# Last chains in PSUM banks of their own, adjacency kept from the convolution, a new order, and 41 matmuls that nobody reads

## What was changed

The convolution stage copies each turned adjacency from PSUM to a new SBUF tile on ScalarE, and VectorE in both stages reads that tile; the last stage neither loads nor turns the adjacency. The freed first bank of "maxima" takes the degrees of the first four batches. The chains of batches 0 and 1 stay in "turned", that of batch 2 goes to maxima bank 0 and that of batch 3 to maxima bank 1. The weight sums and gates of the last batch go to scores bank 0. All four engines' queues of the last stage have a new order, and TensorE's holds 41 added matmuls of 128x512 whose outcome is not read. Core of the diff:

```diff
+            def keep_adj(b):
+                act.wait_ge(s["adj_psum"], b + 1)
+                act.activation(c["adjT"][:, b, :], p_adj[:, :], ACT.Copy).then_inc(s["adj_kept"], 1)
...
                 bring_in(n, n % 2)
                 messages(n, n % 2)
+                keep_adj(n)
...
             def turn_adj(b, q):
-                after(pe, s["aT_ready"], b)
+                after(pe, s["adj_kept"], b)
...
-    adj = sb("adj", [P, 2, J, N])
...
-    p_adj, p_qk = p_m[:, 0, :], p_m[:, 1, :]
+    p_qk = p_m[:, 1, :]
...
+    CHAIN_BANKS = (p_f[:, :], p_f[:, :], p_m[:, 0, :], p_m[:, 1, :])
+    EARLY_DEGREES = 4
+    def low(b):
+        return CHAIN_BANKS[b][:, 0:N]
+    def high(b):
+        return CHAIN_BANKS[b][:, N:2 * N]
+    def sums_bank(b):
+        return p_t[:, 0, :] if b == B_OWN - 1 else p_a[:, :]
+    def degree_bank(i):
+        return p_m[:, 0, :] if i < EARLY_DEGREES else p_f[:, :]
...
-        for i in range(B):
-            after(sp, s["adj_psum"], i - 1)
-            sp.dma_start(adj[:, i % 2, :, :], d["adj"][batch(i)].rearrange("(j p) m -> p j m", p=P))\
-              .then_inc(adj_loaded[i % 2], 16)
...
+        def unread(bank, count):
+            for _ in range(count):
+                pe.matmul(bank, ident16[:, :], pick[:, 0, :, :].rearrange("p e c -> p (e c)"), start=True, stop=True,
+                          skip_group_check=True)
...
-        turn_adj(0)
         turn_x(0)
-        pe.wait_ge(s["xT_ready"], 1)
+        unread(p_t[:, 1, :], 2)
+        project_qk(0)
         turn_x(1)
-        project_qk(0)
+        project_lin(0)
+        score(0)
...
             dve.tensor_tensor(weights[:, i % SLOTS, two, :], att[:, i % 2, two, :],
-                              p_adj.rearrange("p (o n) -> p o n", o=1).broadcast_to([P, 2, J * N]), ALU.mult)\
+                              c["adjT"][:, batch(i):batch(i) + 1, :].broadcast_to([P, 2, J * N]), ALU.mult)\
...
+            "adjT": sb("adjT", [P, B, J * N]),
```

More of the change, by code:

```diff
@@ L1250, in degrees @@
             for j in range(J):
-                last = pe.transpose(f1[:, j * P:(j + 1) * P], degT[:, i % 2, j * P:(j + 1) * P], ident[:, :])
+                last = pe.transpose(degree_bank(i)[:, N + j * P:N + (j + 1) * P], degT[:, i % 2, j * P:(j + 1) * P], ident[:, :])
             last.then_inc(s["degree_psum"], 1)
@@ L1366, in weight_sums @@
                     for h in range(H):
-                        last = pe.matmul(a0[rows(h), to * P:(to + 1) * P], to_row[:, e, :],
+                        last = pe.matmul(sums_bank(b)[rows(h), to * P:(to + 1) * P], to_row[:, e, :],
                                          weights[:, (b * 3 + n) % (2 * SLOTS), h, e * P:(e + 1) * P],
@@ L1375, in gates @@
             for e in range(E):
-                last = pe.matmul(a1[rows(e), :], w_gate[:, e, :], outT[:, b % 2, :, e, :], start=True, stop=True,
+                last = pe.matmul(sums_bank(b)[rows(e), N:2 * N], w_gate[:, e, :], outT[:, b % 2, :, e, :], start=True, stop=True,
                                  tile_position=(0, e * HD), skip_group_check=True)
@@ L1390, in turn_gate_weights @@
             for j in range(J):
-                last = pe.transpose(f1[0:H * E, j * P:(j + 1) * P], flat(g_scaled[:, j * H:(j + 1) * H, :]),
+                last = pe.transpose(high(b)[0:H * E, j * P:(j + 1) * P], flat(g_scaled[:, j * H:(j + 1) * H, :]),
                                     ident[:, :])
@@ L1412, in turn_mix @@
             for j in range(J):
-                last = pe.transpose(f1[:, j * P:(j + 1) * P], mixT[:, j * P:(j + 1) * P], ident[:, :])
+                last = pe.transpose(high(b)[:, j * P:(j + 1) * P], mixT[:, j * P:(j + 1) * P], ident[:, :])
             last.then_inc(s["u_psum"], 1)
@@ L1418, in turn_fx @@
             for j in range(J):
-                last = pe.transpose(f0[:, j * P:(j + 1) * P], flat(unit[:, j * H:(j + 1) * H, :]), ident[:, :])
+                last = pe.transpose(low(b)[:, j * P:(j + 1) * P], flat(unit[:, j * H:(j + 1) * H, :]), ident[:, :])
             last.then_inc(s["fx_psum"], 1)
@@ L1442, in turn_layers @@
             for j in range(J):
-                last = pe.transpose(f0[:, j * P:(j + 1) * P], mix2T[:, j * P:(j + 1) * P], ident[:, :])
+                last = pe.transpose(low(b)[:, j * P:(j + 1) * P], mix2T[:, j * P:(j + 1) * P], ident[:, :])
             last.then_inc(s["u2_psum"], 1)
@@ L1448, in turn_fout @@
             for j in range(J):
-                last = pe.transpose(f1[:, j * P:(j + 1) * P], flat(unit2[:, j * H:(j + 1) * H, :]), ident[:, :])
+                last = pe.transpose(high(b)[:, j * P:(j + 1) * P], flat(unit2[:, j * H:(j + 1) * H, :]), ident[:, :])
             last.then_inc(s["fo_psum"], 1)
@@ L1454, in final_gates @@
             for j in range(J):
-                last = pe.matmul(f0[:, j * H:(j + 1) * H], foT[:, j * P:(j + 1) * P], w_fgate, start=True, stop=True)
+                last = pe.matmul(low(b)[:, j * H:(j + 1) * H], foT[:, j * P:(j + 1) * P], w_fgate, start=True, stop=True)
             last.then_inc(s["f_psum"], 1)
-        turn_adj(0)
         turn_x(0)
-        pe.wait_ge(s["xT_ready"], 1)
+        unread(p_t[:, 1, :], 2)
+        project_qk(0)
         turn_x(1)
-        project_qk(0)
+        project_lin(0)
+        score(0)
         pe.wait_ge(s["xT_ready"], 2)
-        project_lin(0)
+        pe.wait_ge(s["lin_ready"], 1)
         turn_x(2)
-        score(0)
         project_qk(1)
-        pe.wait_ge(s["lin_ready"], 1)
-        pe.wait_ge(s["xT_ready"], 3)
         project_lin(1)
-        turn_x(3)
-        pe.wait_ge(s["qk_ready"], 2)
-        project_qk(2)
+        unread(p_a[:, :], 2)
         pe.wait_ge(s["att_ready"], 2)
         score(1)
+        degree_rows(0)
+        project_qk(2)
+        degrees(0)
         pe.wait_ge(s["lin_ready"], 2)
+        turn_x(3)
         project_lin(2)
[L1478 to L1483, removed]
         pe.wait_ge(s["att_ready"], 4)
         score(2)
-        pe.wait_ge(s["lin_ready"], 3)
-        degrees(0)
         project_qk(3)
-        pe.wait_ge(s["ah_ready"], 4)
-        turn_adj(2)
         pe.wait_ge(s["degree_ready"], 1)
         degree_rows(1)
-        pe.wait_ge(s["qk_ready"], 4)
-        project_qk(4)
-        degrees(1)
         result(0)
@@ L1499, in tensor @@
         turn_result(0)
-        pe.wait_ge(s["ah_ready"], 6)
-        turn_adj(3)
+        degrees(1)
+        pe.wait_ge(s["lin_ready"], 3)
+        turn_x(4)
+        degree_rows(2)
+        project_qk(4)
+        project_lin(3)
+        turn_x(5)
+        pe.wait_ge(s["att_ready"], 8)
+        score(4)
+        project_qk(5)
         pe.wait_ge(s["degree_ready"], 2)
-        degree_rows(2)
-        project_lin(3)
+        degrees(2)
         pe.wait_ge(s["y_ready"], 1)
         result(1)
[L1507 to L1514, removed]
         pe.wait_ge(s["degree_ready"], 3)
@@ L1517, in tensor @@
         turn_result(1)
-        pe.wait_ge(s["att_ready"], 8)
-        score(4)
-        pe.wait_ge(s["degT_ready"], 4)
+        pe.wait_ge(s["lin_ready"], 4)
         project_lin(4)
+        degrees(3)
+        pe.wait_ge(s["att_ready"], 10)
+        score(5)
+        pe.wait_ge(s["lin_ready"], 5)
         turn_x(6)
+        project_lin(5)
         pe.wait_ge(s["y_ready"], 2)
         result(2)
-        pe.wait_ge(s["lin_ready"], 5)
-        degrees(3)
-        pe.wait_ge(s["qk_ready"], 6)
         project_qk(6)
+        turn_ex(0)
@@ L1556, in tensor @@
+        project_lin(6)
+        pe.wait_ge(s["xT_ready"], 8)
+        degree_rows(5)
+        pe.wait_ge(s["kv_ready"], 1)
+        turn_result(3)
+        pe.wait_ge(s["q_ready"], 1)
+        project_qk(7)
+        pe.wait_ge(s["degT_ready"], 6)
+        degree_rows(6)
+        pe.wait_ge(s["qk_ready"], 8)
+        maxima(0, 0, 0)
+        pe.wait_ge(s["lin_ready"], 7)
+        degrees(5)
         pe.wait_ge(s["att_ready"], 14)
         score(7)
-        pe.wait_ge(s["ah_ready"], 14)
-        queries(0)
@@ L1578, in tensor @@
[L1578 to L1584, removed]
+        pe.wait_ge(s["top_ready"], 1)
+        maxima(0, 0, 1)
+        pe.wait_ge(s["degT_ready"], 7)
+        pe.wait_ge(s["degree_ready"], 6)
+        turn_ex(1)
+        pe.wait_ge(s["y_ready"], 4)
+        result(4)
         pe.wait_ge(s["top_ready"], 2)
         maxima(0, 1, 0)
-        pe.wait_ge(s["y_ready"], 6)
@@ L1588, in tensor @@
-        result(6)
-        pe.wait_ge(s["sx_ready"], 2)
-        degrees(7)
+        pe.wait_ge(s["exT_ready"], 2)
+        degrees(6)
+        turn_result(4)
+        result(5)
+        pe.wait_ge(s["degree_ready"], 7)
+        project_lin(7)
         pe.wait_ge(s["top_ready"], 3)
         maxima(0, 1, 1)
-        pe.wait_ge(s["yT_ready"], 7)
-        keys_values(1)
+        pe.wait_ge(s["lin_ready"], 8)
+        degree_rows(7)
+        pe.wait_ge(s["y_ready"], 5)
+        turn_result(5)
+        pe.wait_ge(s["degT_ready"], 8)
@@ L1597, in tensor @@
         maxima(0, 2, 0)
+        pe.wait_ge(s["sx_ready"], 2)
```

(293 more changed lines are left out.)

369 lines of the change are left out of this document (146 added, 223 removed).

## What the kernel has to compute

```python
x = x + gated_conv(layernorm(x), adj)     # L0_gnn: convolution, messages, GRU-like gates
x = x + recurrence(layernorm(x))          # L0_ffn: 30 dependent steps
x = x + graph_attention(layernorm(x), adj)   # L1_gnn
x = x + expert_attention(layernorm(x))       # L1_ffn

# L0_gnn uses adj:   A = exp(-dist) * mask; x_nmp = einsum('bnm,bmd->bnd', A, msg)
# L1_gnn uses it again:
att = sigmoid(einsum('bhxd,bhyd->bhxy', q, k) * scale)
adj_h = adj_matrix[:, None] * att
deg = sum(adj_h, axis=-1); dis = where(deg > 0, deg ** -0.5, 0)
Y = einsum('bhxy,bhyd->bhxd', dis[..., :, None] * adj_h * dis[..., None, :], X)
# L1_ffn, causal attention of 4 experts in 4 heads, then per batch this chain:
gs = softmax(out @ gate_w + gate_b)
mixed = einsum('bnsed,bnse->bnsd', out, gs)
fx = layernorm(mixed + resid)                       # over 32 features of a head
hx = relu(fx @ fc1.T + b1) @ fc2.T + b2             # masked where fx == 0
fout = layernorm(hx + fx)
fg = softmax(fout @ fgate_w.T); result = fout * fg
```

## The kernel as it stood

| what | value |
|---|---|
| median of 3 runs | 660.3 us |
| the profiled execution | 660.78 us; its span on the slowest core 658.8 us |
| spans of the 8 cores | 648.8 to 658.8 us |
| PE, DVE, ACT, POOL busy | 598.4, 467.5, 374.8, 349.8 us |
| mean granted clock of TensorE, by core | 0.946 to 0.962 |
| adjacency loads of the last stage | 8 of 256 KB |

### One profiled run, no edit

The page is one execution under the profiler, slowest core; times in us unless marked ns, Lnnn a source line. Parts: engine busy times, 40 slices in busy tenths (PEclk is TensorE's granted clock), DMA queues, the critical chain, the costliest instruction groups (busy, mean ns, idle before and its releaser), DMA issues. The chain is left out here.

```text
span 658.8 us, 13569 instructions; the slowest of 8 cores (648.8 to 658.8 us)
## 1 busy us (share of the span) xinstructions
PE 598.4 (91%) x4646; PEld 426.1 (65%) x4646; DVE 467.5 (71%) x1531; ACT 374.8 (57%) x1019; POOL 349.8 (53%) x607
## 2 busy tenths in 40 slices
PE   2799999998899999999999999959998899999653
PEld 1688888886577777777777777746665465565422
DVE  3554555449799999999999999954779645752333
ACT  1122222234588889888888898817673665432111
POOL 2371111114699999999999999941666400020221
PEclk9999999998999999999999999978999699998665
DMA  7120001000000000000000000010100000000000
GB/s 205 34 61 17 1 1 33 1 1 0 1 1 1 1 1 1 2 1 1 2 1 2 1 1 1 1 48 19 48 18 1 2 2 1 3 2 9 0 8 17
DMA packets 11192, 9.16 MB, mean 14 GB/s; under 512 B 3061, under 2 KB 10614, under 8 KB 11126
## 3 DMA queue, kind: packets, MB, share of 16 engines
q1 hardware_dynamic: 10624, 8.29, 4.5%
q10 hardware_dynamic: 502, 0.02, 0.0%
HBM read 7.77 MB, written 0.52 MB: 13 GB/s over the span
## 5 line engine op out<-in xcount | busy, mean ns | idle before, releaser
L866 POOL TENSOR_TENSOR r_scale<-r_spread,minus_half 128x2 f32<-128x2 f32 x240 | 169.6, 707 | 30.9 <-DVE r_spread L986 18.8
L60 DVE BATCH_NORM_STATS2 r_bn<-r_h 128x6 f32<-128x256 f32 x240 | 103.4, 431 | 7.8 <-ACT r_h L929 2.4
L929 ACT ACTIVATE r_h<-r_h 128x256 f32<-128x256 f32 x240 | 98.3, 410 | 0.0
L872 POOL TENSOR_SCALAR r_h<-r_h,r_scale 128x128 f32<-128x128 f32 x210 | 79.2, 377 | 0.0
L968 DVE TENSOR_SCALAR r_h<-r_h,r_scale 128x128 f32<-128x128 f32 x240 | 73.6, 307 | 1.6 <-POOL r_scale L866 1.6
L909 PE MATMUL c_gate<-ffn_w,r_hT 128*128 128x128 f32 x384 | 68.3, 300 | 0.0
L909 PEld LDWEIGHTS c_gate<-ffn_w,r_hT 128*128 128x128 f32 x384 | 50.0, 190 | 11.5
L986 DVE TENSOR_SCALAR r_spread<-r_bn 128x2 f32<-128x2 f32 x240 | 52.2, 218 | 0.1
L83 POOL TENSOR_TENSOR rstd<-var,minus_half 128x2 f32<-128x2 f32 x24 | 17.5, 732 | 55.8 <-DVE var L77 55.8
L2594 POOL TENSOR_TENSOR t_u_rstd<-t_u_var,minus_half 128x8 f32<-128x8 f32 x4 | 6.6, 1642 | 71.2 <-DVE t_u_var L2308 71.2
L925 ACT ACTIVATE r_t<-c_gate 128x256 f32<-128x256 f32 x92 | 35.4, 384 | 11.0 <-PE c_gate L909 3.9
(11 more groups left out here) (354 smaller groups left out, 1513.4 us busy)
## 6 DMA issues: line engine op xcount, KB each, us to landing
g_adj<-in_adj SPq DMA_DIRECT2D x8, 256.0 KB, 3.3
t_adj<-in_adj SPq DMA_DIRECT2D x8, 256.0 KB, 2.6
x<-in_x SPq DMA_DIRECT2D x8, 128.0 KB, 6.1
g_w<-in_conv SPq DMA_DIRECT2D x1, 576.0 KB, 11.2
g_w<-in_conv SPq DMA_DIRECT2D x1, 512.0 KB, 10.3
out<-x SPq DMA_DIRECT2D x4, 128.0 KB, 1.8
g_w<-in_wih SPq DMA_DIRECT2D x1, 384.0 KB, 11.8
w_late<-in_w_late SPq DMA_DIRECT2D x1, 322.0 KB
```

Source lines behind the costliest of these rows:

```text
L60: return dve.bn_stats(six, two_tiles.rearrange("p t d -> p d t"))
L866: pool.tensor_tensor(scale[:, g, :], spread[:, g, :], c["minus_half"][:, 0:TG], ALU.pow)\
L872: pool.tensor_scalar(h[:, g, a, :], h[:, g, a, :], scale[:, g, a:a + 1], 1.0, ALU.mult, ALU.mult)\
L929: act.activation(h[:, g, :, :], h[:, g, :, :], ACT.Silu).then_inc(silu_done, 1)
```

## A guess before measuring

It took TensorE to bound the last stage until about 600 us, then a long chain of small steps. Savings of 3.5 + 4 + 3 + 1 + 5 + 4 = 20.5 us took 660 to about 640 us, range 628 to 652.

## Timing with the edit

Change in run time: -3.4%.

The changed kernel takes 638.4 us (median of 4 runs) against 661.7 us before: ratio 0.9661, 95% interval 0.9624 to 0.9699, faster by 3.4%. Each of the two medians counts one run that a slower state of the chip had lengthened (671 and 673 us); the ratio leaves these out. The profiled execution took 638.18 us, its slowest core 636.3 us.

A forecast was written before the change was run, and what follows sets the result against it.

The forecast's parts named there:

- The first wait: Start of the last stage: PE's 5.9 us wait for the adjacency DMA goes, counted as 3.5 us saved.
- The transposes: Full stretch of the last stage: 32 adjacency transposes, 5.4 us on the bounding TensorE, go; 4 us saved.
- The copy on ScalarE, off the path: Convolution: the copy that replaces the adjacency transposes sits on ScalarE, off the path of PE.
- The clock at the stage's start: 440 to 460 us: earlier start and four unread matmuls return 3 us of 5.1 us lost to the half-level clock.
- The clock in the middle: 500 to 540 us: nothing added holds the clock; only the new order could return 1 us of 1.7 + 3.2 us.
- The unread matmuls of the tail: After 600 us: 37 unread matmuls return 7 us of clock loss and delay real work by 2 us, net 5.
- Banks and order: Last chains: own banks and new order let neighbouring chains overlap, shortening turned tiles' 6.3 us wait for VectorE; 4 us saved.
- The way to end slower: Middle: new in-order queues make PE wait, its clock falls, unread matmuls delay work; about 675 us. Over 2% slower: chance 0.03.

## Review

### Why the predicted time held, and which of its steps did not

The main cause of the gain is that the last chains stand in line behind each other less: those of the last two batches in PSUM banks of their own, without the waits that stood beside the shared bank, and above all in a new order of the steps on every engine. With adjacency kept and unread matmuls already in, own banks gave 3.7 us, dropping ten leftover waits of ScalarE and VectorE 4.4 us, and the new order of the tail 9.2 us, from 651.0 to 641.7 us. Together that is 17 of the 22 us between 660.5 and 638.4 us. In the profile it is the stretch from the attention's last exponent to the end: 58.7 us before, 38.6 us with these parts and the unread matmuls in. The 9.2 us hold some clock: in the tail the old order ran at a mean of 0.88 and the new at 1.00 on most cores.

The predicted 640 us (628 to 652) held the measured 638.4 us, but by luck: misses in both directions cancelled. In us, the parts came to -0.7 for the adjacency, 2.3 for the unread matmuls, 3.7, 4.4 and 9.2 for banks, waits and order of the tail, and 3.4 for the rest. Point by point:

- **The first wait, 3.5 us.** The forecast was that dropping the 5.9 us DMA wait brings 3.5 us of time. PE's wait did fall, from 5.9 to 3.5 us, now for the first normalised batch, so at most 2.4 us could be won. With the adjacency kept and nothing else changed the kernel took 662.0 us against 661.3 us: it gained none of it.
- **The transposes, 4 us.** The forecast took 5.4 us of transposes as work on the engine that bounds the stage. This step failed in the same run. PE was busy 26.5 instead of 29.9 of 30 us and waited for the degree steps on VectorE and GpSimd; and its clock, which three cores of the kernel before had seen fall to a mean of 0.74 between 510 and 530 us, fell on all eight (0.71 to 0.83). From the stage's start to the last exponent the median core went from 151.2 to 157.3 us. A PE at 99% busy was in lockstep with other engines, not the one that bounded them.
- **The copy on ScalarE, off the path.** The eight copies cost 4.8 us of ScalarE (0.6 us each), and the last stage starts 1.3 us later (437.1 to 438.4 us, medians of 8 cores); it starts at 438.0 to 439.0 us in every kernel that has the copies. So it was nearly, not quite, off the path. What delays the start was not isolated.
- **The clock at the stage's start, 3 us.** It did not come back: 0.72 before and 0.75 after from 440 to 460 us. PE still waited 3.5 us ahead of its first product, and four unread matmuls did not change that (0.74 without them).
- **The clock in the middle, 1 us.** This was undersized. From 500 to 540 us the mean clock went from 0.90 and 0.84 to 0.91 and 1.00 without one unread matmul in that stretch; the loss as the forecast counted it fell from 4.9 to 18.40 x 0.09 = 1.7 us. What the whole change has beyond the new order of the tail (the order of the middle, a bank for the first degrees, seven more unread matmuls) brings the last 3.3 us, from 641.7 to 638.4 us; the two ratios leave it anywhere between 1 and 6 us. The stretch to the last exponent goes from 157.3 to 151.2 us, and a part of batch 0's chain moves into the tail, which goes from 38.6 to 41.4 us. How much of it is clock was not isolated.
- **The unread matmuls of the tail, 5 us.** They were oversized. Taking all 41 out costs 2.8 us (641.3 against 638.4 us; 0 to 5 us by the intervals), and putting 37 into the old tail alone brought 2.3 us. The forecast multiplied PE's busy time by the missing clock, but in the tail PE's work is only part of the chain; the rest is VectorE, GpSimd and ScalarE (VectorE's last unit step took 0.42 us both before and after). The forecast also left it to the unread matmuls alone to hold the clock of the tail. With none in, it was 0.91 from 600 to 620 us, where the kernel before had 0.79: the new order did that.
- **Banks and order, 4 us.** This was the term that was most off: its parts came to 3.7 + 4.4 + 9.2 us, of which about 3.3 us are clock that the new order brought. The forecast read this term off PE's two waits for VectorE's unit step (6.3 us). Only one of them went; the last batch's still lasts 3.1 us when no unread matmuls fill it. And a chain that stands in line behind another shows no wait where the engine is busy with the other's steps: in the old order the turn of the last batch's sums had its input at 607.44 us and began at 609.82 us, and these 2.4 us count as busy time.
- **The way to end slower**, queues of the middle that make PE wait, at 675 us, did not come true in the time. PE's waits for VectorE's maxima did grow, from 0.5 us (one wait) to 3.5 us (five) between 436 and 580 us, but the mean clock from 500 to 540 us didn't fall.

The order against the clock in the step of 9.2 us: the changed kernel with nothing unread took 42.6 us from the last exponent to the end at a mean clock of 0.84, and the kernel in the old order, with own banks and 37 unread matmuls, 47.9 us at 0.88. So about 5.3 us come from the order and not from the clock. About 3.3 us are clock: cores of the old order at full clock reached the turn of the last gate weights 1.6 us sooner than those at 0.89 (16.6 against 18.2 us), and eight matmuls behind that turn took 3.67 us in the old order and 1.99 us in the new.

What stays open: whether the new order would have gained as much with the chains still in one bank, since it was run only with own banks; what the kept adjacency is worth once the middle has its new order; and what it is in the order of the middle that keeps the slowest core's clock up.

### What to carry to other kernels

In a tail of dependent steps, list what stands in each queue ahead of the last batch's next step: work of other batches there delays the end though the profile shows a busy engine and no wait, and put behind that step the same work fills the wait for the next engine. Chains that share a PSUM bank pay for the sharing (3.7 us here, with 15 guarding waits of TensorE) and for leftover waits of other engines (4.4 us); once these are gone, look at the order again, which gave 9.2 us more. An engine at 99% busy need not bound the stage, so ask what it waits for next once work is taken off it, and count a held clock only for the share of matmul in the chain (2.8 us for 41 unread matmuls). Read every core and not only the slowest: a loss of 6 us on five cores did not show in the time.

### What the runs showed of the hardware

The same program ran with a mean clock of 1.00 on five cores and 0.74 on three in one 20 us stretch; there the three were 5 to 7 us later at the last exponent (156.5 to 158.4 against 151.0 to 151.2 us). PE's busy time was 18.08 us in both cases, so only the count of matmuls and the clock give it away.

In the kernel after, unread matmuls of 128x512 in bf16 run one behind another at the full clock (granted 1.00 from 625 to 628 us). The timeline of PE and of its weight loads, start us and busy us:

```profile
618.08 0.59 PE L1214 MATMUL t_scores<-pick,ident 128*128 128x512 bf16 x2
...
620.78 1.03 PE L1214 MATMUL t_scores<-pick,ident 128*128 128x512 bf16 x4
...
625.24 2.58 PEld L1214 LDWEIGHTS t_scores<-pick,ident 128*128 128x128 bf16 x13
625.35 2.97 PE L1214 MATMUL t_scores<-pick,ident 128*128 128x512 bf16 x13
```

From four to thirteen of them is (2.97 - 1.03) / 9 = 0.216 us each. The Trainium skill, TensorE: Matmul & The Clock Gate, Back-to-back issue gap, gives N / 2.4 + 2.5 ns for a lone matmul at full clock, 215.8 ns for 512 columns; the trace agrees. For a stream in which each matmul has its weight load the same section of the Trainium skill gives about 131 ns; these have one each (13 loads to 13 matmuls) and take 216 ns, and the measurement decides. The 13 matmuls ahead of the last batch's final turn take 3.0 us of PE's queue; the unit step that this turn needs ended at 628.56 us, and the turn began at 628.62 us: they stood in idle time and delayed nothing.
